# Graph attention over 8192 entities on eight cores: five tiles of the last segment masked by VectorE without a score product, entities in the adjacency queue, one bank of denominators

## The chip, the cores and the metric

The kernel runs on the 8 cores of one Trainium2 chip. Each core has 1024 of the 8192 rows; entities and weights are repeated, and no core talks to another. The time is that of the slowest core in device microseconds; over the runs shown it is a median.

## What is computed

```python
Wh = x @ W; We = entities @ W
scores = (Wh @ a1)[:, None] + (We @ a2)[None, :]      # s_i + t_j
e = where(scores > 0, scores, 0.2 * scores)
e = where(adj > 0, e, -9e15)
h = softmax(e, axis=1) @ entities + x                 # 8192 x 8192, entities 8192 x 64
out = layernorm(x + elu(h))
```

adj is an int32 matrix of 8192 x 8192 with few ones. The scores are a sum of a number per row, s, and one per entity, t; the exponential and the product with the entities (64 columns) are done for every pair.

## The kernel before

The entities stand on the partitions, 127 to a tile (partition 96 is left for a guard row), 65 tiles; the 1024 rows of a core are the columns. The tiles are in five segments of 2, 10, 12, 17 and 24 (first tiles 0, 2, 12, 24, 41). Nothing bounds the scores in advance, so each segment has a guard per row, made of the largest t among the row's neighbours in the segment.

**Codes and guards (VectorE).** The adjacency comes through GpSimd's DMA queue (L383) as int32 and lands as bf16, in 19 pieces: tiles 0-1, 2-4, 5-9, 10-11, 12-14, 15-17, 18-19, 20-22, 23, 24, then mostly five at a time. find_code (L768) makes of a tile a code, edge times a shifted t. find_largest (L784) takes the maximum over pairs of tiles, fold_largest (L792) folds the two halves. TensorE turns the result (turn_largest, L549), make_guard (L804 to L812) works the guard beta out, TensorE spreads it as a row (spread_beta, L557), and ScalarE keeps the row in bf16 (L435). Everything of a segment must have been coded before its guard; no score of the segment is made before it. LEADS says how many tiles ahead of a segment its maxima are turned: after tiles 1, 9, 18 and 36. steps_to_guard is the list of VectorE's steps, and the loop over k gives out a share of them per tile. The entities come in two parts (tiles 0-23 and 24-64) through SP's queue, the second (1312 KB) once the third adjacency piece has landed (L351, L345). find_t (L712 to L719) makes t of a part; for the second part it stands whole among the steps of segment 2, ahead of the code of tile 20. find_w (L732 to L748) then makes shifts and biases; the codes of tiles from 24 on need them.

**Tiles.** A tile goes one of two ways. On ScalarE (BY_ACT): relu (L412) writes into a PSUM slot of two banks, TensorE adds the score product, two matmuls with score_weights (L577), and ScalarE takes the exponential (L419). On VectorE: TensorE makes the product into the empty slot, VectorE adds with one scalar_tensor_tensor (make_expo, L826), ScalarE takes the exponential (L422). ON_ACT is the share of ScalarE's way. The first tiles of a segment get the guard row by two more matmuls (L583); for the others SP copies the row into partition 96 of the codes (L360). weigh (L597) multiplies the probabilities by the entities, fp32, two tiles behind the score; add_up (L613) sums them per column once a pair of tiles is complete, with a weight column of ones. All this is in one order on TensorE, the list USES, which also rotates the three PSUM slots among tiles and the small products.

**Denominators.** In segment 4, pairs 0 to 4, 7 and 8 (ADDED) are not summed by TensorE: GpSimd's queue adds them with accumulating DMAs onto three tiles (L390, L394), which add_up_sums (L623) sums at the end. At each segment's end ScalarE evicts both accumulators (L442, L449), TensorE turns both (L630, L639), ScalarE keeps them (L453, L455). The joins (L882 to L910) and the tail (L938 on) are VectorE's. GpSimd adds the entity tiles for rows without any edge (L379), one per accumulating DMA.

**Rings.** The probabilities of a pair have a slot; four pairs are in the ring, eight in the last segment.

## Time and profile before

| | us |
|---|---|
| median of 3 runs (200.77 to 202.32) | 201.56 |
| the profiled execution | 200.64 |
| its span, slowest core (196.7 to 199.1 over the cores) | 199.1 |
| PE busy | 151.5 (76%) |
| ACT busy | 136.0 (68%) |
| DVE busy | 129.9 (65%) |
| POOL busy | 32.8 (16%) |
| HBM read | 36.49 MB |

Busy time is summed over instructions of an engine, overlaps left out; idle time of an engine that nothing waits for costs nothing. In a row of the timeline the two first numbers are start and duration in us, and a bracket names the idle time before the instruction and what ended it. PE is TensorE, DVE VectorE, ACT ScalarE, POOL GpSimd.

### The profile page before, as it was taken

The page shows a single profiled execution, that of the slowest core. Times are in us where ns is not written, and L with a number is a line of the kernel's source. Part 1 is how long each engine was busy: PE and PEld are TensorE (multiplying, and loading weights), DVE is VectorE, ACT ScalarE, POOL GpSimd, SP SyncE. Part 2 cuts the span into 40 slices and gives each one's busy share as a digit, 9 for nine tenths or more (in the row PEclk, how much of TensorE's full clock was granted, in tenths as well). Part 3 has the DMA queues.
Part 4 walks back from the last instruction along what each step waited for, and adds up shares of the span by engine and source line. Part 5 has one row for each costly group of instructions (what it writes and reads, how often), then busy time and mean ns, then how long its engine had stood idle before and what let it go on. Part 6 is the DMA issues. An engine that isn't in the chain of part 4 may idle for free.

```text
span 199.1 us, 2870 instructions; the slowest of 8 cores (196.7 to 199.1 us)
## 1 busy us (share of the span) xinstructions
PE 151.5 (76%) x785; PEld 39.2 (20%) x785; DVE 129.9 (65%) x255; ACT 136.0 (68%) x144; POOL 32.8 (16%) x51
## 2 busy tenths in 40 slices
PE   1405340289997699969999999899999989999700
PEld 0104100211312122312213212221133212222200
DVE  3296679648997897978948695731224494760494
ACT  2003124278897988767999998779899999994210
POOL 7940000000000000000000000000587733600000
PEclk9999999999999999999999999999999999999975
DMA  4999999999999999999999500000579994990001
GB/s 61 200 168 174 163 173 229 222 175 174 184 165 180 173 164 179 178 177 166 186 169 175 106 0 0 0 2 11 211 194 188 195 199 87 193 208 5 3 0 54
DMA packets 5738, 27.34 MB, mean 137 GB/s; under 512 B 892, under 2 KB 986, under 8 KB 4442
## 3 DMA queue, kind: packets, MB, share of 16 engines
q0 software_dynamic: 4752, 24.38, 68.2%
q1 hardware_dynamic: 826, 2.77, 5.6%
q8 instruction: 7, 0.11, 0.2%
q14 instruction: 9, 0.07, 0.2%
q10 hardware_dynamic: 144, 0.00, 0.0%
HBM read 36.49 MB, written 0.26 MB: 185 GB/s over the span
## 4 chain that ended last, share of the span: by engine, by line
PE 45%; DMA 21%; DVE 18%; issue 10%; ACT 2%; POOL 2%; DVEq 1%; another core or an unknown queue 0%; ACTq 0%; POOLq 0%
DMA mask<-adj 21%; PE acc L597 20%; PE z L577 11%; PE acc_den L613 8%; DVE largest L784 4%; DVE mask L768 3%; POOL mask L383 2%; DVE t_raw L716 2%; DVE largest L712 2%; PE z L583 1%; ACT probs L419 1%; DVE largest L792 1%; PE z L549 1%; PE z L630 1%; PE acc_den L623 1%
## 5 line engine op out<-in xcount | busy, mean ns | idle before, releaser
L412 ACT ACTIVATE z<-s_row,t 128x1024 f32<-128x1024 f32 x48 | 53.5, 1114 | 9.1 <-DVE t_max L804 6.0
L597 PE MATMUL acc<-probs,ent_sb 128*64 128x512 f32 x204 | 54.7, 624 | 0.2 <-ACT probs L422 0.2
L419 ACT ACTIVATE probs<-z,t 128x1024 f32<-128x1024 f32 x39 | 42.9, 1108 | 10.0 <-PE z L577 5.8
L577 PE MATMUL z<-mask,score_weights 128*128 128x512 bf16 x130 | 39.4, 396 | 4.4 <-ACT beta_row L435 3.8
L768 DVE TENSOR_SCALAR mask<-mask,w_col 128x1024 bf16<-128x1024 bf16 x65 | 28.9, 481 | 10.1 <-DMA mask<-adj 9.6
L784 DVE TENSOR_TENSOR largest<-largest,mask 128x2048 bf16<-128x2048 bf16 (+1 forms) x24 | 28.7, 1197 | 0.7 <-DVE mask L768 0.5
L613 PE MATMUL acc_den<-probs,ones 128*1 128x512 f32 x188 | 25.8, 591 | 0.0
L826 DVE SCALAR_TENSOR_TENSOR probs<-s_row,t_neg,z 128x1024 f32<-128x1024 f32 x12 | 15.3, 1278 | 15.0 <-PE z L577 15.0
L390 POOL DMA_DIRECT2D mask<-mask x3 | 1.7, 556 | 129.2 <-ACT mask L419 127.8
L422 ACT ACTIVATE probs<-probs,t_col 128x1024 f32<-128x1024 f32 x12 | 13.7, 1145 | 6.5 <-DVE probs L826 6.5
L577 PEld LDWEIGHTS z<-mask,score_weights 128*128 128x128 bf16 x130 | 8.7, 98 | 42.2 <-issue 40.0
L597 PEld LDWEIGHTS acc<-probs,ent_sb 128*64 128x64 f32 x204 | 10.7, 136 | 22.2 <-issue 22.2
L549 PE MATMUL z<-ident_bf,largest 128*128 128x128 bf16 x40 | 3.8, 254 | 14.3 <-DVE largest L792 14.3
L597 PE MATMUL acc<-mask,ent_sb 128*64 128x512 f32 x56 | 14.4, 612 | 0.1
L826 DVE SCALAR_TENSOR_TENSOR mask<-s_row,t_neg,z 128x1024 f32<-128x1024 f32 x5 | 6.4, 1279 | 11.1 <-PE z L583 8.3
L379 POOL TENSOR_TENSOR largest<-largest,ent_sb 128x320 f32<-128x320 f32 x11 | 12.8, 1163 | 0.0
L464 ACT ACTIVATE s_row<-z 128x1024 f32<-128x1024 f32 x1 | 1.0, 1025 | 14.8 <-PE z L533 14.8
L383 POOL DMA_DIRECT2D mask<-adj x19 | 10.2, 630 | 0.3 <-issue 0.3
L419 ACT ACTIVATE mask<-z,t 128x1024 f32<-128x1024 f32 x9 | 9.9, 1101 | 0.3 <-PE z L583 0.3
L804 DVE TENSOR_REDUCE t_max<-z 128x8 f32<-128x1024 f32 x5 | 6.1, 1225 | 5.1 <-PE z L549 5.1
L394 POOL DMA_DIRECT2D mask<-mask x7 | 6.6, 949 | 8.9 <-ACT mask L422 6.3
L583 PE MATMUL z<-beta_row,ones_bf 1*128 1x512 bf16 x36 | 7.6, 421 | 0.0
(116 smaller groups left out, 118.1 us busy)
## 6 DMA issues: line engine op xcount, KB each, us to landing
mask<-adj POOLq DMA_DIRECT2D x8, 1280.0 KB, 76.2
mask<-mask POOLq DMA_DIRECT2D x10, 512.0 KB, 4.9
mask<-adj POOLq DMA_DIRECT2D x4, 768.0 KB, 35.7
mask<-probs POOLq DMA_DIRECT2D x4, 512.0 KB, 7.4
mask<-adj POOLq DMA_DIRECT2D x3, 512.0 KB, 25.5
...
```

Of the source, the lines that this page charges most:

```text
L379: nc.gpsimd.tensor_tensor(ent_parts, before, ent_sb[:, k:k + CHUNK, :], ALU.add).then_inc(ent_added, 1)
L383: pool.dma_start(mask[:, at:end, :], adj[c, :, i:i + end - at, :]).then_inc(adj_in[q], 16)
L412: nc.scalar.activation(scores(u % Z_SLOTS), s8_row[:], ACT.Relu, bias=t_8[:, k:k + 1]).then_inc(relu_made, 1)
L419: ins = nc.scalar.activation(probs_of(k), scores(slot), ACT.Exp, bias=t_2[:, k:k + 1])
L422: ins = nc.scalar.activation(probs_of(k), probs_of(k), ACT.Exp, bias=t_col[:, k:k + 1])
L577: mm = pe.matmul(z[:, slot, half], score_weights[:], mask[:, k, half_cols(half)], start=not BY_ACT[k], stop=True, skip_group_check=True)
L583: mm = pe.matmul(z[:, slot, half], ones_bf[at:at + 1, :], beta_row[at:at + 1, s % 2, :], start=False, stop=True, skip_group_check=True)
L597: mm = pe.matmul(acc[half * F:(half + 1) * F, :], ent_sb[:, k, :], probs_of(k)[:, half_cols(half)], start=(k == FIRST[s]), stop=(k == FIRS ...
L613: mm = pe.matmul(acc_den[at:at + 1, :], ones[:, 0:1], probs_of(q)[:, half_cols(half)], start=(PAIR[q] == FIRST_ADDED_UP[s]), stop=True, sk ...
L768: nc.vector.tensor_scalar(mask[:, k, :], mask[:, k, :], 0.0, w_col[:, k:k + 1], ALU.is_gt, ALU.mult).then_inc(code_made, 1)
L784: nc.vector.tensor_tensor(to, before, mask[:, first:last + 1], ALU.max).then_inc(largest_made, 1)
L826: nc.vector.scalar_tensor_tensor(out=probs_of(k), in0=s8_row[:], scalar=t_neg8[:, k:k + 1], in1=scores(Z_OF[k]), op0=ALU.max, op1=ALU.add) ...
```

## The change

- **Setup.** s (find_s) is made behind the first segment's codes, not before; its row is spread behind the first turn of maxima. Biases are made behind the first guard. Both tiles of segment 0 go to ScalarE.
- **LEADS** become 1, 7, 6, 6: the maxima are turned after tiles 1, 5, 18 and 35.
- **Entities.** The second part is a DMA of GpSimd's queue, behind the piece with tiles 20 to 22 and ahead of that with tile 23.
- **find_t** of that part is cut into blocks, given out one per tile behind the guard of segment 2; its minimum is turned by a use of its own behind tile 9. Codes of tile 24 and on come behind it.
- **Plain tiles.** Tiles 45, 49, 53, 57 and 61 have no score product and no PSUM slot. VectorE takes max(s, -t) plus the guard row (fp32, kept once by keep_row), and then the minimum with code plus t_edge: a pair without an edge gets a value far below. ScalarE's exponential follows. ON_ACT of the last segment is 0.7: 13 tiles by ScalarE's way, 6 by VectorE's, 5 plain (before 15 and 9).
- **Denominators.** One bank for all segments: the weights are `pick[:, s, :]`, five columns of which one is ones, so segment s adds to row s of its group. No eviction, turn or keeping of denominators until the end; the join of the five is in the tail. Pairs 4 to 6 of segment 3 (tiles 32 to 37) are added by DMA too, onto two more tiles.
- **Ring.** Five pairs in segment 3; the slot used longest ago is taken.

```diff
-ON_ACT = [0.34, 1, 0.67, 0.75, 0.6]
-LEADS = [1, 3, 6, 5]
+ON_ACT = [0.6, 1, 0.67, 0.75, 0.7]
+LEADS = [1, 7, 6, 6]
-T_AT = [0, 20]
+MIN_AT = [0, -3]
-ENT_AFTER_PIECE = [0, 2]
+ENT_AFTER_PIECE = [0, 7]
-ADDED_PAIRS = [0, 1, 2, 3, 4, 7, 8]
-ACCUMULATORS = 3
-LATE_PAIRS = 4
+ADDED_PAIRS = [[], [], [], [4, 5, 6], [0, 1, 2, 3, 4, 7, 8]]
+ACCUMULATORS = [0, 0, 0, 2, 3]
+LATE_PAIRS = [0, 0, 0, 1, 4]
+PLAIN = [[], [], [], [], [4, 8, 12, 16, 20]]
+ROW_AT = 1
+PLAIN_AHEAD = 1
...
+                for part in range(1, PARTS):
+                    if q == ENT_AFTER_PIECE[part]:
+                        tiles = slice(T_PARTS[part], T_PARTS[part + 1])
+                        pool.dma_start(ent_sb[:, tiles], ent[:, tiles]).then_inc(ent_in[part], 16)
...
+            def keep_row(s, slot):
+
+                act.wait_ge(row_spread, WITH_PLAIN.index(s) + 1)
+                nc.scalar.activation(guard_rows[s], scores(slot), ACT.Copy).then_inc(row_kept, 1)
...
-                if pair[0] == FIRST[s] and s > 0:
-                    pe.wait_ge(den_evicted, s)
                 for q in pair:
                     for half in range(HALVES):
                         at = (SLOT[q] % 2 * HALVES + half) * P // 4
-                        mm = pe.matmul(acc_den[at:at + 1, :], ones[:, 0:1], probs_of(q)[:, half_cols(half)],
-                                       start=(PAIR[q] == FIRST_ADDED_UP[s]), stop=True, skip_group_check=True)
+                        mm = pe.matmul(acc_den[at:at + S, :], pick[:, s, :], probs_of(q)[:, half_cols(half)],
+                                       start=(PAIR[q] == 0), stop=True, skip_group_check=True)
...
+            def spread_row(s, slot):
+
+                pe.wait_ge(beta_row_made, s + 1)
+                for half in range(HALVES):
+                    at = (2 + half) * P // 4
+                    mm = pe.matmul(z[:, slot, half], ones_bf[at:at + 1, :], beta_row[at:at + 1, s % 2, :],
+                                   start=True, stop=True)
+                mm.then_inc(row_spread, 1)
...
+            def make_plain(k):
+
+                dve.wait_ge(row_kept, WITH_PLAIN.index(SEG[k]) + 1)
+                if k >= FIRST[SEG[k]] + ROW_TILES[SEG[k]]:
+                    dve.wait_ge(beta_in[SEG[k]], 16 * HALVES)
+                dve.wait_ge(t_ready, 2 * T_PART[k] + 2)
+                wait_probs_free(dve, k)
+                nc.vector.scalar_tensor_tensor(out=probs_of(k), in0=s8_row[:], scalar=t_neg8[:, k:k + 1],
+                                               in1=guard_rows[SEG[k]], op0=ALU.max, op1=ALU.add).then_inc(plain_step, 1)
+                dve.wait_ge(plain_step, NTH[k] + 1)
+                nc.vector.scalar_tensor_tensor(out=probs_of(k), in0=mask[:, k, :], scalar=t_edge[:, k:k + 1],
+                                               in1=probs_of(k), op0=ALU.add, op1=ALU.min).then_inc(plain_made, 1)
...
+                if k == begin[s] and s > 0:
+                    make_guard(s)
+                    if s + 1 < S and T_PART_OF[s + 1] > T_PART_OF[s]:
+                        part = T_PART_OF[s + 1]
+                        t_blocks_left = [(part, n) for n in range(len(T_BLOCKS[part]) + 1)]
...
+                if k + PLAIN_AHEAD < KT and IS_PLAIN[k + PLAIN_AHEAD]:
+                    make_plain(k + PLAIN_AHEAD)
+                if k - 1 in MIN_USES:
+                    part = MIN_USES[k - 1]
+                    for block_of in t_blocks_left:
+                        find_t(*block_of)
+                    t_blocks_left = []
+                    keep_min(part, USES.index((MIN, part)) % Z_SLOTS)
+                    find_w(part)
+                    shift_s(part)
+                    find_biases(part)
+                if len(t_blocks_left) > 1:
+                    find_t(*t_blocks_left.pop(0))
+                    if len(t_blocks_left) == 1:
+                        find_t(*t_blocks_left.pop(0))
```

## Rows read from the trace of the kernel before

**Rows 1.** Spans and mean granted clock of two cores.

```profile
core 1: 199.1 us, clock 0.982
...
core 7: 198.7 us, clock 0.983
```

**Rows 2.** Busy time in stretches of core 1: PE, PEld, DVE, ACT, POOL; PEclk; DMA share; GB/s.

```profile
26.00:42.00 16.00, 3.81 (x22) 1.40 (x20) 12.52 (x21) 5.90 (x6) 0.00 (x0) 1.00 1.02 207
...
42.00:54.00 12.00, 12.00 (x54) 2.39 (x54) 9.23 (x11) 9.85 (x11) 0.00 (x0) 1.00 1.05 174
...
141.00:156.00 15.00, 14.94 (x68) 4.35 (x69) 4.23 (x4) 13.91 (x16) 11.34 (x14) 1.00 0.81 199
...
156.00:185.50 29.50, 28.71 (x140) 6.05 (x136) 15.94 (x25) 24.77 (x25) 9.09 (x11) 1.00 0.74 139
```

**Rows 3.** TensorE's timeline of core 1: start, duration, line, idle before.

```profile
51.15 1.04 PE L613 MATMUL acc_den<-probs,ones 128*1 128x512 f32 x8
...
62.63 0.61 PE L549 MATMUL z<-ident_bf,largest 128*128 128x128 bf16 x8 [1.14 <-DVE largest L792]
...
86.89 0.61 PE L549 MATMUL z<-ident_bf,largest 128*128 128x128 bf16 x8 [1.88 <-DVE largest L792]
...
126.46 0.61 PE L549 MATMUL z<-ident_bf,largest 128*128 128x128 bf16 x8 [0.95 <-DVE largest L792]
```

**Rows 4.** VectorE in the timeline of core 1.

```profile
26.36 0.88 DVE L768 TENSOR_SCALAR mask<-mask,w_col 128x1024 bf16<-128x1024 bf16 x2 [2.56 <-DMA mask<-adj]
...
48.79 1.22 DVE L712 TENSOR_TENSOR largest<-ent_sb,wa 128x1024 f32<-128x1024 f32 x1
...
55.99 0.49 DVE L768 TENSOR_SCALAR mask<-mask,w_col 128x1024 bf16<-128x1024 bf16 x1
...
59.70 0.48 DVE L768 TENSOR_SCALAR mask<-mask,w_col 128x1024 bf16<-128x1024 bf16 x1
...
65.35 0.17 DVE L812 TENSOR_SCALAR beta<-guard_b 128x8 bf16<-128x8 f32 x1
...
67.04 2.07 DVE L768 TENSOR_SCALAR mask<-mask,w_col 128x1024 bf16<-128x1024 bf16 x5
...
121.31 1.28 DVE L826 SCALAR_TENSOR_TENSOR probs<-s_row,t_neg,z 128x1024 f32<-128x1024 f32 x1 [1.94 <-PE z L577]
...
123.64 0.48 DVE L768 TENSOR_SCALAR mask<-mask,w_col 128x1024 bf16<-128x1024 bf16 x1
```

**Rows 5.** Tile 23's DMA in the view of L383: core 1, and core 7's landing.

```profile
L383 POOL DMA_DIRECT2D mask<-adj x1: 613/613/613, 6.4 to 6.4; - x1
...
DMA to landing us min/median/max: 47.9/47.9/47.9
...
DMA to landing us min/median/max: 45.5/45.5/45.5
```

**Rows 6.** TensorE's first pair of the long run; a stretch of the tail (columns of rows 2).

```profile
41.17 1.01 PE L577 MATMUL z<-mask,score_weights 128*128 128x512 bf16 x2 [0.94 <-ACT beta_row L435]
...
192.00:194.00 2.00, 0.00 (x0) 0.00 (x0) 1.88 (x16) 0.00 (x0) 0.00 (x0) 0.52 0.00 0
```

**Rows 7.** Pieces of the chain (start, duration, what); a group by form.

```profile
92.33 1.01 PE acc L597 x4
...
93.34 0.97 PE acc_den L613 x8
...
94.31 0.54 PE z L577 x2
...
182.15 1.27 PE acc_den L623 x10
...
L412 ACT ACTIVATE z<-s_row,t 128x1024 f32<-128x1024 f32 x48 | 53.5, 1114 | 9.1 <-DVE t_max L804 6.0 <-ACT s_row L464 0.2
```

**Rows 8.** L900 and L379 by themselves: duration in ns, least, median, most.

```profile
L900 DVE TENSOR_TENSOR mask<-mask x3: 692/693/1778, 164.4 to 169.7; 128x512 f32<-128x512 f32 x3
...
L379 POOL TENSOR_TENSOR largest<-largest,ent_sb x11: 875/1158/1473, 142.1 to 169.5; 128x320 f32<-128x320 f32 x11
```

384 lines of the change are left out of this document (239 added, 145 removed).

## The prediction, written before the result was known

> **What bounds the kernel now.** I read the spans of the cores first [rows 1]: core 1 sets the time with 199.1 us, core 7 is next with 198.7. The profiled execution took 200.64 us, 1.5 more than its span; the median of the runs shown is 201.56. I work out a difference in us on the trace and add it to the median.
>
> The busy time by stage comes second [rows 2]. Up to 42 us TensorE has little to do (3.81 busy of 16). From 42 us on it is nearly full: 12.00 of 12 up to 54, 28.71 of 29.5 in the last stretch; between 141 and 156 ScalarE is nearly as full as TensorE (13.91 of 15). So the end is set by when segment 1 can start, by TensorE's own work after that, and by what makes it stop in between. Its stops are in the third view, TensorE's timeline [rows 3]: each time it turns the column maxima of a segment (L549) it has waited for VectorE's fold: 1.14 us behind tile 9, 1.88 behind tile 18, 0.95 behind tile 36 (and, in the same view at 69.25, 1.83 for the guard row of segment 2).
>
> What VectorE does before those folds is the fourth view [rows 4]: find_t of the second entity part (L712, L716, L719) takes 48.79 to 55.99, 7.20 us; then come the last codes of segment 2, the fold, the guard up to 65.52, the shifts up to 67.04 and the codes of segment 3 up to the fold before 86.89. The landings are the fifth [rows 5]: the piece with tile 23 was issued at 6.4 and landed 47.9 us later on core 1 (54.3) and 45.5 later on core 7 (51.9). VectorE took tile 23 at 59.70 only, so today that landing delays nothing.
>
> **The early part: LEADS 3 to 7, entities in the adjacency queue, find_t behind the guard.** TensorE is now to turn segment 2's maxima after tile 5, not tile 9. It is in order, so scores of tile 6 and all behind wait for the fold, and the fold needs tile 23. TensorE comes to that point at 52.1 today (end of L613 at tile 5 [rows 3]); tile 1 goes to ScalarE, so VectorE has one L826 less ahead of guard 1 and the point comes 1.2 us sooner, 50.9. The new order of the setup (find_s behind the codes) makes the first guard about 1.5 us earlier; the codes of tiles 5 to 9 wait for their landing at 26.3 all the same [rows 4], so I cost it at nothing; without that cover it would gain those 1.5 us.
>
> When does tile 23 land? Its piece is behind piece 7 and now behind the 1312 KB of entities, that went through SP's queue beside it. In 26:42 the DMAs moved 207 GB/s x 16 us = 3.3 MB, of which 1.34 were entities; at the 174 GB/s of 42:54 the other 1.97 MB take 11.3 us, so the entities displaced 4.7 us of adjacency [rows 2]. In the new place they cost between 3.9 us (at the rate at which the adjacency is read, twice what it writes) and 7.7 us (1.34 MB at 174 GB/s). I take the same 4.7, as all the bytes ahead of tile 23 are the same, so L, its landing, is as now: 51.9 to 54.3, middle 53.0. The Trainium skill, "Trainium Kernel Development and Optimization", section Key Constraints, says that the DMAs of all queues run on the same 16 engines and interleave. By that rule only the order changes and L stays; the sum by the upper bound would put L at 56.
>
> From L on, step by step, all by rows 3 and 4: the turn (L549) starts 2.98 us after the landing (0.16 from a landing to its code, 2.82 from the last code at 123.64 to L549 at 126.46). With L = 53.0 TensorE stands from 50.9 to 56.0, 5.1 us. Its clock: before the first long run a score pair took 1.01 us at 41.17, against 0.54 in the steady stretch [rows 7], and the matmuls ran so for 3.8 us, up to 45.0 (the granted clock reads 1.00 there, so the durations must serve); behind the last matmul, which ends before 190, the granted clock falls to 0.52, the 1.2 GHz level [rows 6]. So after 5 us of standing I take the slow rate once more, 1.9 us lost and 0.4 on the turn. The Trainium skill, "TensorE: Matmul & The Clock Gate", Part 1, has the idle array falling back to 1.2 GHz; the trace agrees by those rows, and without that loss the next sum would be 1.1 us less.
>
> Tile 6 is scored at L+3.8. Tiles 6 to 9 cost 4 x 0.54 + 4 x 1.01 + 2 x 0.97 [rows 7] and 0.35 for L557, plus 1.9 (the small ones are from the same chain as rows 7: L557 0.34, L583 0.32, L639 0.44, L630 0.59): TensorE comes to the minimum's turn at L+14.2. VectorE: guard 2.89 after the turn's start, then find_t 7.20: L+13.1, hidden behind that. Then 0.9 for the minimum's turn and its reduction, 1.7 for shifts and biases (1.58 now, one operation more): codes of segment 3 start at L+16.8. They took 19.85 us to L549, of which 1.06 was a DMA wait that has gone: 18.8. The turn for segment 3 starts at L+35.6; TensorE itself, with 19.6 us of work for tiles 10 to 18 (nine scores, four rows, nine L597, four L613, one L639), arrives at L+34.3. With L = 53.0 that is 88.6 against 86.89: **+1.7 us** (core 1's L gives +3.0, core 7's +0.6). Each us of L is a us of time. The stops of 1.14, 1.83 and 1.88 go, but one of 5.1 and a slow start come.
>
> **Segment 3.** One bank of denominators takes away a turn of four (L630, 0.59), and on ScalarE L449 (0.59) and L455 (0.18) per segment [rows 7]. The wider weights (5 columns against 1 in the same group of 32) I cost at nothing: L613 with 1 column has 8 instructions in 0.97, L597 with 64 has 4 in 1.01, so it is the moving side that takes the time; if the groups of four no longer ran together it would be four times 0.97. Pairs 4 to 6 are no longer added by TensorE, 3 x 0.97. But the turn for segment 4 now stands after tile 35, and the fold follows VectorE's L826 of tile 35: that one starts 1.2 us behind its score (120.09 to 121.31), and one maximum, the fold and the way to L549 take 3.4 more, 4.6 in all. TensorE, with pair 4's 0.97 gone, is there after 0.97 + 1.87 = 2.8 and waits 1.8 instead of 0.95. So: -0.59 -0.97 +0.85 -1.94, and +0.35 for the guard row spread in segment 4 (L583, 0.32): **-2.3**. Bounds: -3.9 if nothing is given back, 0 if ScalarE is the limit (its ACT tiles take two activations, 2.15 from start to start, the DVE ones 1.05, by L412 [rows 7]; so 1.9 per tile against TensorE's 1.55 without the sum and 2.03 with it). The pairs' six DMAs start near 113; the page's GB/s is at 0 behind 115, such a DMA takes 4.9 to 7.4 us there, and its slot is used again 8 pairs later, so nothing waits for them.
>
> **Segment 4, tiles 41 to 51.** Now 135.36 to 156.72, 21.4 us; ScalarE has 7 x 2.15 + 4 x 1.05 + 1.95 of evictions (0.60 + 0.59 + 0.59 + 0.18) = 21.2, so it is the bound there. After: 6 ACT tiles, 5 others, and 1.03 + 0.6 + 0.57 for keep_row, L442 and L453: 20.35. The plain tiles cost VectorE 2 x 1.28 (price of L826; below: 0.48, the price of L768, above: 2.75, see next), 5 of them 12.8, against 3 L826 fewer. Tile 45 is made behind the L826 of tile 44, so ScalarE may wait for it some 0.3. **-0.6**, bounds -2.5 (TensorE's sum) and +1.0.
>
> A plain tile reads two tensors of SBUF, L826 reads one and PSUM. Where GpSimd was adding entity tiles (L379), VectorE's two-input operations stood: the one L900 that met it took 1.78, the others 0.69 [rows 8]. The Trainium skill, "SBUF — State Buffer", has it that an operation of VectorE with two SBUF inputs and one of GpSimd block one another; the rows agree. By them a plain operation can wait up to 1.47, the longest L379; the 12 additions lie between 139.8 and 171. For tile 45 it would cost ScalarE up to 1.7 us; for the others VectorE is tiles ahead. I take none of it beyond the 0.3.
>
> **Tiles 52 to 64.** TensorE-bound, 28.0 us. Three scores go (3 x 0.48), two more partial sums come (8 instructions of L623 at 1.27 for ten: 1.0): **-0.5**, bounds -1.5 and +1.0. Tail: five operations for four up to the reciprocal, at 0.27 each: **+0.3**.
>
> Sum: 1.7 - 2.3 - 0.6 - 0.5 + 0.3 = -1.4. **201.56 - 1.4 = 200.2 us**; for the profiled execution's own 200.64, 199.2.
>
> **Rivals.**
> *Tile 23 late (slower).* At the upper bound of the entities' price L is 56 (57.3 by core 1's landing); the time rises with L: 203.2 to 204.5, 203.8 in the middle. It equals that of before at L = 54.4 and is 1% slower at 56.4. For it: the adjacency's rate never was above 174 with this queue alone. Against it: the bytes are the same. 0.20.
> *No long wait.* If the entities let tile 23 pass beside them, so that it lands near 49.5 (VectorE's other codes of the segment, 12 and 5 maxima from 38.3 on, are done by then), the turn starts at 52.5 and TensorE stops for 1.6 us, about the stops of now, with no slow start. VectorE's chain without the 1.1 us of that start then gives L + 34.5 = 84.0, 2.9 ahead of now instead of 1.7 behind: 200.2 - 4.6 = 195.6. For it: in 26:42 two queues moved more than one. 0.20.
> *ScalarE takes the gain.* The pairs' 1.94 shrinks to 0.5, tiles 41 to 51 give 0: 200.2 + 1.4 + 0.6 = 202.2; the plain tiles then pay for nothing. For it: 13.91 of 15 busy; against it: the wait at the turn lets ScalarE catch up. 0.18.
> *The forecast*, own range 198.5 to 201.9: 0.42.
>
> A measurement of this kernel tells about 1% from no change. Faster (below 199.5): the second rival's 0.20 and 0.17 of the forecast. Slower (above 203.6): half of the first rival, and 0.12 of the forecast and the third for bounds that fall together (clock, port, ScalarE). Within 1%: 0.41. The range leaves about half of the second rival out below and half of the first above: 195.8 to 203.8.
>
> **What would show it.** Right: L549 for segment 2 at 55 to 57 with a wait of 3 us or more, score pairs of about 1 us behind it; the wait at segment 3 under 1 us, at segment 4 near 1.8; last add_up about 1.8 us earlier. Wrong: tile 23 landing outside 51 to 55, a wait under 2 us at tile 5, L613 groups above 1.0 us, ScalarE waiting over 1 us for a plain tile.

## The result, and the profile after

The changed kernel takes 204.26 us (median of 4 runs, 203.63 to 205.05) against 201.81 us of the kernel before beside it: ratio **1.0127**, 95% interval 1.0093 to 1.016. It is slower by 1.3%; the prediction was 200.2. The profiled execution has 203.63 us with a span of 202.1, so the difference from the one before (200.64) is 3.0 us, in the span.

The spans of the cores answer to [rows 1]; core 0 is the slowest now.

```profile
core 0: 202.1 us, clock 0.963
...
core 7: 199.9 us, clock 0.917
```

The busy time of the stages answers to [rows 2]: first the changed kernel's core 0.

```profile
42.00:54.00 12.00, 8.69 (x42) 1.38 (x38) 5.39 (x9) 6.31 (x7) 0.00 (x0) 1.00 1.04 223
141.00:156.00 15.00, 13.31 (x60) 3.54 (x58) 9.99 (x8) 13.25 (x15) 11.37 (x15) 1.00 0.76 198
126.92:190.60 63.68, 58.32 (x282) 13.94 (x283) 38.35 (x53) 51.52 (x52) 25.17 (x29) 1.00 0.73 149
```

Then the kernel before on its core 1, the whole last stage alone (from the turn of segment 4's maxima to the last turn of sums; the last row above is the same stage).

```profile
126.46:188.22 61.76, 60.01 (x298) 14.37 (x299) 27.05 (x48) 51.38 (x53) 21.86 (x26) 1.00 0.57 121
```

TensorE has 1.7 us less to do in this stage, and yet the stage is 1.9 us longer: it stands for 5.4 us instead of 1.8. The two stages do not begin at the same tile: the turn of segment 4's maxima stands behind tile 36 before and behind tile 35 now. From tile 41's score (135.36 before, 135.79 now) to the last turn of sums, the same tiles in both, it is 52.86 us before and 54.81 now, with TensorE busy for 51.11 and 49.80. Over the stage VectorE has 11.3 us more; ScalarE has as much as before. TensorE's timeline on core 0 answers to [rows 3]:

```profile
49.65 1.04 PE L686 MATMUL acc_den<-probs,pick 128*5 128x512 f32 x8
56.12 1.01 PE L624 MATMUL z<-ident_bf,largest 128*128 128x128 bf16 x8 [5.43 <-DVE largest L901]
56.92 1.06 PE L652 MATMUL z<-mask,score_weights 128*128 128x512 bf16 x2
...
67.72 0.65 PE L601 MATMUL z<-ident,part_min 128*128 128x128 f32 x4
...
89.49 0.61 PE L624 MATMUL z<-ident_bf,largest 128*128 128x128 bf16 x8 [1.24 <-DVE largest L901]
...
126.92 0.61 PE L624 MATMUL z<-ident_bf,largest 128*128 128x128 bf16 x8 [1.73 <-DVE largest L901]
...
152.38 1.08 PE L672 MATMUL acc<-mask,ent_sb 128*64 128x512 f32 x4 [0.44 <-ACT mask L489]
...
157.73 1.08 PE L672 MATMUL acc<-mask,ent_sb 128*64 128x512 f32 x4 [0.66 <-ACT mask L485]
```

VectorE's timeline answers to [rows 4] (L877 is find_code, L810 find_t, L819 the minimum, L948 and L951 the first and the second operation of a plain tile):

```profile
53.29 0.49 DVE L877 TENSOR_SCALAR mask<-mask,w_col 128x1024 bf16<-128x1024 bf16 x1 [4.08 <-DMA mask<-adj]
...
59.42 1.23 DVE L810 TENSOR_TENSOR largest<-ent_sb,wa 128x1024 f32<-128x1024 f32 x1
...
66.45 0.20 DVE L805 TENSOR_REDUCE part_min<-t_raw 128x1 f32<-128x41 f32 x1
68.48 0.29 DVE L819 TENSOR_REDUCE t_min<-z 128x1 f32<-128x128 f32 x1 [1.83 <-PE z L601]
...
146.55 1.71 DVE L951 SCALAR_TENSOR_TENSOR mask<-mask,t_edge 128x1024 f32<-128x1024 bf16 x1
...
151.49 1.70 DVE L951 SCALAR_TENSOR_TENSOR mask<-mask,t_edge 128x1024 f32<-128x1024 bf16 x1
...
159.55 2.08 DVE L951 SCALAR_TENSOR_TENSOR probs<-mask,t_edge,probs 128x1024 f32<-128x1024 bf16 x1
```

ScalarE's timeline shows the copy of the guard row (L510, keep_row) and who waits for the first plain tile, and GpSimd's what ran beside it:

```profile
141.11 1.01 ACT L510 ACTIVATE mask<-z 128x1024 f32<-128x1024 f32 x1
...
148.36 1.15 ACT L485 ACTIVATE mask<-mask,t_raw 128x1024 f32<-128x1024 f32 x1 [1.47 <-DVE mask L951]
```

```profile
145.75 1.43 POOL L434 TENSOR_TENSOR largest<-largest,ent_sb 128x320 f32<-128x320 f32 x1
```

**The stages.** Four points on TensorE's timeline part every run: the turns of maxima of segments 2, 3 and 4 and the last turn of sums. Per kernel, least to most over the eight cores, in us, with its timed ratio. The columns are: segment 2's turn and segment 3's turn (points in time), then how long from segment 3's turn to segment 4's, and from there to the last turn of sums.

| kernel | ratio (95%) | turn 2 | turn 3 | 3 to 4 | 4 to last |
|---|---|---|---|---|---|
| before | 1 | 61.3-62.6 | 84.5-86.9 | 39.6 | 61.8 |
| changed | 1.0127 (1.0093-1.016) | 54.3-56.1 | 87.3-89.5 | 37.4 | 63.7 |
| e1 | 1.0062 (1.0025-1.0099) | 51.3-53.0 | 84.4-87.5 | 37.9-40.3 | 63.7 |
| e2 | 1.0070 (1.0041-1.0099) | 54.6-57.6 | 87.8-91.0 | 37.4 | 62.9 |
| e3 | 1.0113 (1.0074-1.0152) | 54.0-57.6 | 87.0-91.0 | 39.2 | 62.4 |
| e4 | 1.0267 (1.0231-1.0304) | 54.7-57.1 | 87.5-90.5 | 37.4 | 66.2 |
| e5 | 1.0101 (1.0079-1.0123) | 60.8-63.1 | 85.9-90.1 | 37.4-38.4 | 63.7 |
| e6 | 1.0015 (0.9993-1.0036) | 60.7-63.1 | 87.1-89.7 | 37.4-38.5 | 62.9 |
| e7 | 1.0035 (1.0013-1.0057) | 51.8-53.6 | 85.4-88.1 | 37.5-38.9 | 63.7 |
| e8 | 1.0063 (1.0038-1.0087) | 55.3-57.3 | 88.9-90.5 | 37.4-37.5 | 62.4 |
| e9 | 1.0000 (0.9974-1.0027) | 60.3-61.9 | 84.2-87.2 | 37.4-39.0 | 63.7 |
| e10 | 0.9916 (0.9901-0.9931) | 60.4-61.9 | 84.8-86.6 | 37.4-37.7 | 62.9 |
| e11 | 1.0085 (1.0051-1.012) | 54.3-57.1 | 86.8-90.1 | 37.4 | 63.7 |
| e12 | 0.9924 (0.9899-0.9949) | 60.2-61.7 | 84.5-87.0 | 37.4-39.0 | 62.4 |
| e13 | 1.0123 (1.0078-1.0169) | 55.6-58.6 | 88.7-91.8 | 37.4 | 63.7 |
| e14 | 1.0014 (0.9982-1.0045) | 52.3-54.3 | 86.0-88.8 | 37.7-40.2 | 62.9 |
| e15 | 1.0026 (0.9999-1.0053) | 61.2-63.3 | 86.0-88.0 | 37.4-39.0 | 63.0 |
| e16 (e10 again) | 0.9906 (0.9875-0.9937) | 60.2-62.1 | 84.8-86.2 | 37.4-38.2 | 62.9 |
| e17 (e15 again) | 0.9984 (0.996-1.0009) | 60.3-62.2 | 84.2-87.0 | 37.4-37.8 | 63.0 |
| e18 | 0.9867 (0.9833-0.99) | 60.6-62.1 | 85.3-86.8 | 37.4-37.5 | 61.8 |

Turn 2 stands behind tile 5 in the rows changed, e1 to e4, e7, e8, e11, e13 and e14, behind tile 9 in the others. Turn 4 stands behind tile 36 in the row before and behind tile 35 in all others, so the last two columns of the row before are not for the same tiles as those of the others. In the last column the cores of most kernels agree to 0.1 us (most apart: 0.37 in e8, 0.26 in the changed kernel, where the middle core is given); the turns of segments 2 and 3 differ by 1 to 4 us between the cores of one kernel, with the landings of the adjacency and with stops. So a tenth counts in the last column and not in the turns.

A ratio is against the kernel before, timed in the same series. Between series it moves a little: e10 and its repetition e16 differ by 0.1%, e15 and e17 by 0.4%. So a few tenths of a percent between two series say little by themselves, and are read here together with the stages. Slowest core against slowest core, the changed kernel's 3.0 us are +2.60 (89.49 less 86.89) - 2.14 + 1.92, and +0.62 behind the last turn (11.50 for 10.88).

### The profile page after: what moved, and what is told of

Same layout as the page of the kernel before. It is cut to its first block, busy times and chain, and to the rows that moved or that the text cites. A ratio compares the mean times of both kernels' runs of the same rounds, so it can differ in the third digit from the quotient of the medians.

```text
span 202.1 us, 2783 instructions; the slowest of 8 cores (199.9 to 202.1 us)
## 1 busy us (share of the span) xinstructions
PE 149.1 (74%) x749; PEld 39.0 (19%) x749; DVE 140.2 (69%) x264; ACT 133.4 (66%) x136; POOL 38.7 (19%) x58
## 4 chain that ended last, share of the span: by engine, by line
PE 39%; DMA 23%; DVE 18%; issue 12%; ACT 4%; POOL 3%; DVEq 1%; ACTq 0%; POOLq 0%
DMA mask<-adj 23%; PE acc L672 17%; PE z L652 9%; PE acc_den L686 7%; DVE mask L877 3%; POOL mask L438 2%; DVE largest L893 2%; ACT probs L489 2%; DVE mask L1018 1%; DVE probs L937 1%; DVE mask L937 1%; PE acc_den L699 1%; PE z L658 1%; PE z L624 1%; PE z L714 1%
## 5 line engine op out<-in xcount | busy, mean ns | idle before, releaser
L479 ACT ACTIVATE z<-s_row,t 128x1024 f32<-128x1024 f32 x47 | 52.2, 1114 | 17.3 <-DVE t_max L913 14.2
L672 PE MATMUL acc<-probs,ent_sb 128*64 128x512 f32 x188 | 51.6, 635 | 1.6 <-ACT probs L489 1.3
L489 ACT ACTIVATE probs<-z,t 128x1024 f32<-128x1024 f32 x37 | 40.6, 1104 | 7.7 <-PE z L658 5.1
L652 PE MATMUL z<-mask,score_weights 128*128 128x512 bf16 x120 | 37.7, 403 | 5.6 <-ACT beta_row L505 4.0
L877 DVE TENSOR_SCALAR mask<-mask,w_col 128x1024 bf16<-128x1024 bf16 x65 | 28.3, 482 | 9.4 <-DMA mask<-adj 9.2
L448 POOL DMA_DIRECT2D mask<-probs x2 | 1.2, 612 | 109.3 <-ACT probs L489 109.0
L686 PE MATMUL acc_den<-probs,pick 128*5 128x512 f32 x156 | 21.7, 593 | 0.0
L672 PE MATMUL acc<-mask,ent_sb 128*64 128x512 f32 x72 | 18.3, 609 | 1.9 <-ACT mask L485 0.7
L937 DVE SCALAR_TENSOR_TENSOR probs<-s_row,t_neg,z 128x1024 f32<-128x1024 f32 x9 | 11.5, 1278 | 9.0 <-PE z L652 8.4
L652 PEld LDWEIGHTS z<-mask,score_weights 128*128 128x128 bf16 x120 | 8.1, 100 | 40.2 <-issue 38.8
L672 PEld LDWEIGHTS acc<-probs,ent_sb 128*64 128x64 f32 x188 | 10.1, 138 | 22.8 <-issue 22.8
L937 DVE SCALAR_TENSOR_TENSOR mask<-s_row,t_neg,z 128x1024 f32<-128x1024 f32 x4 | 5.1, 1281 | 10.8 <-PE z L658 8.2
L492 ACT ACTIVATE probs<-probs,t_col 128x1024 f32<-128x1024 f32 x9 | 10.3, 1145 | 2.6 <-DVE probs L937 2.6
L452 POOL DMA_DIRECT2D mask<-probs x6 | 5.8, 972 | 10.7 <-ACT probs L489 5.6
```

What stands on the lines that cost most here:

```text
L452: pool.dma_start(to, probs_of(k), accum_op=ALU.add).then_inc(den_added[SUM_OF[k]], 16)
L479: nc.scalar.activation(scores(u % Z_SLOTS), s8_row[:], ACT.Relu, bias=t_8[:, k:k + 1]).then_inc(relu_made, 1)
L489: ins = nc.scalar.activation(probs_of(k), scores(slot), ACT.Exp, bias=t_2[:, k:k + 1])
L492: ins = nc.scalar.activation(probs_of(k), probs_of(k), ACT.Exp, bias=t_col[:, k:k + 1])
L652: mm = pe.matmul(z[:, slot, half], score_weights[:], mask[:, k, half_cols(half)], start=not BY_ACT[k], stop=True, skip_group_check=True)
L672: mm = pe.matmul(acc[half * F:(half + 1) * F, :], ent_sb[:, k, :], probs_of(k)[:, half_cols(half)], start=(k == FIRST[s]), stop=(k == FIRS ...
```

## The experiments

**e1: the entities behind tile 23's piece.**

```diff
-ENT_AFTER_PIECE = [0, 7]
+ENT_AFTER_PIECE = [0, 8]
```

> The changed kernel with one number different: the second entity part stands one piece later in GpSimd's queue, behind the piece with tile 23. Theory 'the landing of tile 23 sets segment 2's guard, and TensorE's stop behind tile 5 goes through to the end': tile 23 lands about 4.7 us earlier (53.1 to near 48.4), VectorE takes it at 49.3, segment 2's L624 starts near 52.1 instead of 56.1 with a wait of 1 to 2 us instead of 5.4, score pairs behind it take 0.6 us and not 1.06, codes of segment 3 start near 65 instead of 70.8, segment 3's L624 near 84.5 instead of 89.5; time 199.3 us, ratio to the kernel before 0.988. Rival 'later waits take it back, the plain tiles are what costs': L624 of segment 3 moves, the end does not follow by more than 1 us; 203.3 or more, ratio 1.008 or more.

1.0062. The wait at tile 5 fell from 3.6-5.4 to 0.65-2.4 us, segment 2's turn came 2.7 us sooner (middle core), segment 3's 2.2. Tile 23 landed 4.5 us sooner (47.6 for 52.1, middle core), as expected; VectorE takes its code directly behind other codes on every core, so the turn now waits for VectorE's own work, and the 2.7 us are less than the landing was worth. But part of the gain is given back: TensorE now stands for 1.3 to 3.4 us ahead of segment 3's turn, and on three cores (1, 3 and 7) matmuls behind that stop run at half speed. TensorE, core 7 of e1:

```profile
87.51 1.01 PE L624 MATMUL z<-ident_bf,largest 128*128 128x128 bf16 x8 [3.44 <-DVE largest L901]
88.32 1.06 PE L652 MATMUL z<-mask,score_weights 128*128 128x512 bf16 x2
89.31 1.98 PE L672 MATMUL acc<-probs,ent_sb 128*64 128x512 f32 x4
91.21 1.89 PE L686 MATMUL acc_den<-probs,pick 128*5 128x512 f32 x8
```

The same four took 0.61, 0.60, 1.08 and 1.04 in the changed kernel at 89.49 and behind. This core needs 40.3 us to segment 4's turn where the changed kernel needs 37.4: 2.8 us lost, and it is the slowest. The ratio lies between the theory's 0.988 and the rival's 1.008: the place of the entities is half of the loss (0.65 of 1.27%), not all of it.

**e2: no plain tiles.**

```diff
-ON_ACT = [0.6, 1, 0.67, 0.75, 0.7]
+ON_ACT = [0.6, 1, 0.67, 0.75, 0.6]
-PLAIN = [[], [], [], [], [4, 8, 12, 16, 20]]
+PLAIN = [[], [], [], [], []]
```

> The changed kernel without plain tiles: none in the last segment, ScalarE's share there back at 0.6 (15 tiles by ScalarE, 9 by VectorE, as before), no guard row kept. Theory 'the plain tiles cost more than their score products': the stretch from tile 41's score to tile 52's goes back from 22.9 to about 21.2 us, no wait of ScalarE for L951; time 202.7 us, ratio 1.005. Rival 'they pay as forecast (scores and activations saved, only the early wait costs)': 1.1 us slower than the changed kernel, 205.4, ratio 1.018.

1.0070, and the last stage 62.91 for 63.67 us. As the theory had it, the plain tiles cost more than their score products save: 0.8 us of the stage.

**e3: GpSimd's entity sums ahead of segment 3's added pairs.** A scratch of their own, and all 12 additions behind `beta_made` of segment 3.

```diff
...
+            pool.wait_ge(beta_made, S - 1)
+            for k in range(CHUNK, KT, CHUNK):
+                sum_tiles(k)
...
-            pool.wait_ge(beta_made, S)
-            ent_tiles_left = list(range(CHUNK, KT, CHUNK))
+            ent_tiles_left = []
...
```

> The changed kernel with GpSimd's twelve entity additions (L434) moved ahead of the denominators' DMAs, behind segment 3's guard, on a tile of their own: no GpSimd tensor operation is left in segment 4. Theory 'the plain tiles are slow because two SBUF inputs meet GpSimd's additions': L951 takes 1.28 five times (now 1.71, 1.70, 2.08, 1.28, 1.28), L1013, L1018 and L1023 lose their 0.7 to 2.7 us too, ScalarE's first wait for L951 falls from 1.47 to about 1.0; time 203.5, ratio 1.009. Rival 'tile 45 is late because it stands behind tile 44's L937 on VectorE': durations fall but the end moves by 0.2 us at most, ratio 1.012.

1.0113: the last stage is 1.3 us shorter, the one ahead of it 1.8 longer. All five L951 (L955 here) take 1.28 now, on core 7:

```profile
L955 DVE SCALAR_TENSOR_TENSOR mask<-mask,t_edge x4: 1283/1284/1285, 149.8 to 179.7; 128x1024 f32<-128x1024 bf16 x4
L955 DVE SCALAR_TENSOR_TENSOR probs<-mask,t_edge,probs x1: 1283/1283/1283, 162.4 to 162.4; 128x1024 f32<-128x1024 bf16 x1
```

So what made them dear is GpSimd's work. Moved, it slows VectorE in segment 3 instead, and there operations with one input from SBUF too: five codes take 4.53 us, 2.07 in the changed kernel and before [rows 4], and a maximum (L897) takes 1.70 to 1.89 for 1.22. VectorE, core 7 of e3:

```profile
93.87 4.53 DVE L881 TENSOR_SCALAR mask<-mask,w_col 128x1024 bf16<-128x1024 bf16 x5
```

TensorE then stands for ScalarE (0.50 and 0.92 us on this core).

**e4: pairs 4 to 6 of segment 3 on TensorE.**

```diff
-ADDED_PAIRS = [[], [], [], [4, 5, 6], [0, 1, 2, 3, 4, 7, 8]]
-ACCUMULATORS = [0, 0, 0, 2, 3]
+ADDED_PAIRS = [[], [], [], [], [0, 1, 2, 3, 4, 7, 8]]
+ACCUMULATORS = [0, 0, 0, 0, 3]
```

> The changed kernel with the pairs 4 to 6 of segment 3 summed by TensorE again (no DMA adds them, three partial sums at the end instead of five). Theory 'TensorE is the bound there': its wait at segment 4's L624 falls from 1.73 to about 0.9, two more sums of 0.97 stand before tile 41 and the end loses 1.0 of partial sums: 1.1 us slower, 205.4, ratio 1.018. Rival 'ScalarE is the bound there, so the sums cost nothing': the end comes 0.5 to 1.0 us earlier, 203.5, ratio 1.009.

1.0267, more than either had. From segment 3's turn to segment 4's it takes 37.4 like the others; the last stage is 66.2. There the first plain tiles met GpSimd far worse (VectorE, ScalarE, TensorE of core 7):

```profile
147.19 2.08 DVE L948 SCALAR_TENSOR_TENSOR mask<-s_row,t_neg,mask 128x1024 f32<-128x1024 f32 x1
...
149.37 2.65 DVE L951 SCALAR_TENSOR_TENSOR mask<-mask,t_edge 128x1024 f32<-128x1024 bf16 x1
...
152.11 1.15 ACT L485 ACTIVATE mask<-mask,t_raw 128x1024 f32<-128x1024 f32 x1 [3.60 <-DVE mask L951]
...
153.41 1.22 PE L672 MATMUL acc<-mask,ent_sb 128*64 128x512 f32 x4 [2.00 <-ACT mask L485]
```

Behind the stop of 2.00 us TensorE runs at half speed for some matmuls on all cores but core 2 (on core 1 1.97 for 1.08). So this run does not price the pairs; e15 to e17 do.

**e5: the early part undone.** LEADS 3, entities in SP's queue, find_t whole ahead of tile 20's code. The minimum kept a use of its own.

```diff
-LEADS = [1, 7, 6, 6]
+LEADS = [1, 3, 6, 6]
-ENT_AFTER_PIECE = [0, 7]
+ENT_AFTER_PIECE = [0, 2]
...
+                    if k == 20:
+                        for n in range(len(T_BLOCKS[1]) + 1):
+                            steps_to_guard.append((find_t, (1, n)))
...
```

> The changed kernel with its early part taken back: the maxima of segment 2 turned after tile 9 again, the entities in SP's queue behind the third piece, find_t of the second part whole ahead of the code of tile 20. Segment 3, segment 4 with its plain tiles, and the one bank of denominators stay. Theory 'the early part is the larger loss': the turn for segment 3 comes back from 89.5 to about 86.9, nothing else moves, 2.6 us less than the changed kernel's 204.3: 201.7, ratio 1.000. Rival 'the later stages take it back' (as they did when the entities alone were put behind tile 23, which removed 4.5 us of waiting and gave 1.3 us): 203.0, ratio 1.006.

1.0101, nearly nothing gained, where the theory had 1.000 and the rival 1.006, and not for the rival's reason: segment 2's turn is back at 61.7 (before 61.9), but segment 3's comes 26.6 us behind it (middle core) where it was 23.5. ScalarE's timeline, core 0:

```profile
58.37 1.12 ACT L479 ACTIVATE z<-s_row,t 128x1024 f32<-128x1024 f32 x1
63.66 1.12 ACT L479 ACTIVATE z<-s_row,t 128x1024 f32<-128x1024 f32 x1 [4.18 <-DVE t_max L913]
```

The relu of tile 11 waits for the slot that holds the maxima. With a use more in the rotation of three slots (maxima, minimum, tile 10, tile 11) tile 11 gets the maxima's slot; before, it was tile 12. By itself this costs little. On cores 3, 6 and 7 segment 3's turn comes 25.0 to 25.3 us behind segment 2's. On the other five it comes 26.6 to 27.0 us behind it: there TensorE, having stood 2.40 us for the guard row, goes on at half speed, and VectorE waits for it. TensorE and VectorE, core 0; on core 7 the same products and sums take 0.39 and 1.08, and L937 waits 0.80:

```profile
70.66 0.60 PE L658 MATMUL z<-beta_row,ones_bf 1*128 1x512 bf16 x2
71.19 1.97 PE L672 MATMUL acc<-probs,ent_sb 128*64 128x512 f32 x4
...
78.42 1.28 DVE L937 SCALAR_TENSOR_TENSOR probs<-s_row,t_neg,z 128x1024 f32<-128x1024 f32 x1 [2.33 <-PE z L658]
```

**e6: e5 without plain tiles.**

> The same, and no plain tiles besides (share of ScalarE's way 0.6 again in the last segment). What is left of the change is segment 3's added pairs, LEADS 6 ahead of the last segment, the one bank of denominators and the new setup. Theory 'the two losses add up': 1.000 less the 0.6% that the plain tiles alone cost: 0.994, 200.6 us. Rival 'one bound stands behind both, so that the second repair gives nothing': as without the second repair, 1.000.

1.0015, 0.86% under e5: the plain tiles' price again, on top of the other loss. The expected 0.994 was reckoned from 1.000 for e5, which came out at 1.0101.

**e7: e1 with TensorE kept busy ahead of segment 3's turn.**

```diff
             def turn_largest(s, slot):
+                for n in range({3: 8}.get(s, 0)):
+                    pe.matmul(z[:, slot, 0], score_weights[:], mask[:, FIRST[s] - 7, half_cols(0)], start=True, stop=True)
```

> The kernel with the entities behind tile 23's piece, and 8 matmuls (128x512, bf16, into the slot of the turn, nobody reads them) between tile 18's work and the turn of segment 3's maxima, where TensorE otherwise stands for 2.1 to 3.4 us and then runs its next pairs at 1.0 instead of 0.54 us. They take 1.9 us of the wait. Theory 'the slow stretch behind the stop costs the time': the run behind the turn comes 1.6 to 2.8 us sooner and the slowest core loses its 203.0: ratio about 0.995 (without them 1.006). Rival 'the stop itself is the price': 1.006 as before, and the pairs' durations do not matter.

1.0035, between the two, in another series than e1. Every turn of segment 3 takes 0.61 now, and the worst core needs 38.9 us from it to segment 4's turn for 40.3. The slow stretch was worth some 0.3%, not 1.1%; as e1 is of another series, that is no more than a size.

**e8: the changed kernel without 11 of GpSimd's 12 entity sums.**

```diff
-            ent_tiles_left = list(range(CHUNK, KT, CHUNK))
+            sum_tiles(CHUNK)
...
```

> The changed kernel with 11 of GpSimd's 12 additions of entity tiles left out (the sum for rows without an edge is then not the sum over all entities; no row here lacks an edge). Theory 'the plain tiles are dear because VectorE's two-input operations stand while GpSimd adds': L951 goes from 1.7 and 2.1 us to 1.28, ScalarE's waits for it vanish, segment 4 is 1.3 us shorter: 203.0, ratio 1.006. Rival 'their place in ScalarE's order is what costs': L951 at 1.28, but the stops of TensorE for ScalarE at tiles 45 to 53 stay, ratio 1.012.

1.0063, last stage 62.35 us: 1.3 less, as the theory had it, 0.4 of it ahead of tile 52's score (31.4 us behind segment 4's turn for 31.8) and 0.9 behind. On core 3 (L947 is L951):

```profile
L947 DVE SCALAR_TENSOR_TENSOR mask<-mask,t_edge x4: 1283/1284/1287, 147.5 to 177.4; 128x1024 f32<-128x1024 bf16 x4
L947 DVE SCALAR_TENSOR_TENSOR probs<-mask,t_edge,probs x1: 1285/1285/1285, 160.1 to 160.1; 128x1024 f32<-128x1024 bf16 x1
```

The rival has its part too. ScalarE's wait for the first plain tile stays, at 1.04 us for 1.47 (core 3):

```profile
148.90 1.15 ACT L481 ACTIVATE mask<-mask,t_raw 128x1024 f32<-128x1024 f32 x1 [1.04 <-DVE mask L947]
```

And TensorE's four stops of 0.4 to 0.7 us at tiles 45 to 51 stay, the last of them here:

```profile
158.28 1.08 PE L668 MATMUL acc<-mask,ent_sb 128*64 128x512 f32 x4 [0.66 <-ACT mask L481]
```

What the plain tiles cost without GpSimd is read from tile 41's score to tile 52's, in e2 (core 7, no plain tiles) and then in e8 (core 3; columns of [rows 2]):

```profile
137.34:159.03 21.69, 21.11 (x94) 5.16 (x95) 5.38 (x6) 20.06 (x22) 13.37 (x17) 1.00 0.78 180
```

```profile
136.76:159.29 22.53, 20.22 (x91) 5.01 (x91) 10.42 (x14) 21.03 (x23) 6.01 (x9) 1.00 0.74 173
```

The stretch is 0.84 us longer, and ScalarE is busy for 0.97 more and idle for as long (1.63 and 1.50). It starts 18 activations of tiles in both between these two scores (seven relus and eleven exponentials in e2, six and twelve in e8); what e8 has on top is the copy of the guard row, 1.01 us. ScalarE waits in e2 as well, 1.26 us for TensorE. So the wait for the first plain tile does not come on top; the copy does, and nothing of ScalarE's work is saved up to tile 52. This is read from two traces; no run leaves the copy out alone.

**e9: e5, and the minimum shares the slot of segment 2's maxima, as before.**

```diff
-            if k in MIN_USES:
-                USES.append((MIN, MIN_USES[k]))
...
             def turn_largest(s, slot):
+                if s + 1 < S and T_PART_OF[s + 1] > T_PART_OF[s]:
+                    spread_min(T_PART_OF[s + 1], slot)
+                    pe.wait_ge(min_kept, T_PART_OF[s + 1] + 1)
...
+                if s == 2:
+                    steps_to_guard.append((keep_min, (1, USES.index((LARGEST, 2)) % Z_SLOTS)))
...
```

> The kernel with the early part undone (1.0101), with one thing more taken back: the minimum of the second part has no use of its own in the rotation of the three PSUM slots, it is spread into the slot of segment 2's maxima ahead of them, as in the kernel before. Theory 'the extra use is what kept the loss': with it the rotation reaches the slot of the maxima one tile sooner, ScalarE's relu of tile 11 waits 4.2 us for t_max and TensorE comes to segment 3's turn at 88.1 on the middle core instead of 85.2; without it the turn comes at 85 to 86 and the ratio falls by 1.2 to 1.4%: about 0.997. Rival 'the longer setup and biases of VectorE are what kept it' (shifts and biases take 2.33 us there against 1.58): ratio 1.007 or more.

1.0000, between the theory and the rival. Segment 3's turn is 24.8 us behind segment 2's, 1.8 less than in e5, and the wait of ScalarE is gone (core 0):

```profile
57.59 1.12 ACT L477 ACTIVATE z<-s_row,t 128x1024 f32<-128x1024 f32 x1
58.65 1.10 ACT L487 ACTIVATE probs<-z,t 128x1024 f32<-128x1024 f32 x1
59.84 1.12 ACT L477 ACTIVATE z<-s_row,t 128x1024 f32<-128x1024 f32 x1
```

So the use in the rotation, with the slow stretch that follows its stops on five cores of e5, cost 1.0% in the old order. The edit also lets VectorE keep the minimum ahead of the fold instead of behind the guard; on core 0 that is 0.3 us of the 1.8 (from the turn to the codes of segment 3, 5.2 us for 5.5). The early part as a whole, this use included, is the 1.3% between e9 and the changed kernel.

**e10: e9 without plain tiles.**

> The same without plain tiles (ScalarE's share 0.6). What is left: segment 3's pairs by DMA, LEADS 6 ahead of the last segment, one bank of denominators. If the losses add up, 0.997 less the 0.86% that the plain tiles cost between the two kernels with the early part undone: 0.988, 200.0 us. Rival, TensorE is no longer what bounds the last segment once it comes there 3 us earlier: 0.995.

0.9916: faster than both kernels. It lies as far from the theory's 0.988 as from the rival's 0.995; but from the 1.0000 that e9 measured, 0.86% less is 0.9914, so the two losses add up.

**e11: the changed kernel with TensorE kept busy at tile 5** (14 matmuls, as in e7 with `{2: 14}`).

> The changed kernel with 14 matmuls (128x512, bf16, read by nobody) ahead of the turn of segment 2's maxima, 3.4 us of the 3.6 to 5.4 that TensorE stands there. The prediction priced the slow stretch behind that stop at 1.9 us of TensorE's work plus 0.4 on the turn. Theory 'it costs what was priced': the pairs behind the turn take 0.54 instead of 1.06, and segment 3's turn comes 1 to 2 us sooner: ratio 1.003 to 1.008. Rival 'VectorE's find_t sets the time there, so the slow stretch is hidden': the pairs get faster, the turn for segment 3 does not move by more than 0.5, ratio 1.010 to 1.013.

1.0085. On six of eight cores the turn takes 0.61 for 1.01, and segment 3's turn stands 32.5 us behind it for 33.0: 0.4 us on the middle core. The rival had the mechanism (find_t sets the time there); the ratio lies between what the two gave, 1.008 and 1.010, and its interval reaches into both.

**e12: e9 without GpSimd's entity sums**, plain tiles in.

> The kernel of e9, plain tiles in, with 11 of GpSimd's 12 additions of entity tiles left out (they matter only for rows without an edge). Between this and e10 stands what a plain tile costs where GpSimd leaves VectorE alone. Theory 'their whole price is the meeting with GpSimd': as fast as e10 or faster, since 2.6 us of TensorE's scores are gone (0.985 to 0.988). Rival 'most is their wait in ScalarE's order and the guard row kept for them': 0.990 to 0.994, between e9 and e10.

0.9924. Last stage 62.35 against e10's 62.91: five plain tiles that meet nobody save 0.6 us there, with 2.6 us of scores gone, and in the time no difference from e10 can be told. The ratio is the rival's: without GpSimd's sums the plain tiles are still not worth their scores. e12 leaves GpSimd's sums out and e10 does not; no run is without both.

**e13: the changed kernel with the minimum in the slot of segment 2's guard**, that use at tile 9; no extra use.

```diff
...
                     elif kind == BETA:
                         spread_beta(q, slot)
+                        if q == 2:
+                            spread_min(1, slot, 1)
...
```

> The changed kernel with the minimum turned into the free half of the slot that spreads segment 2's guard, and that use moved from tile 7 to tile 9; so the rotation has no extra use, and the turn after tile 5 with its wait for tile 23 stays. Theory 'the extra use costs here as in the old order': segment 3's turn comes 1 to 2 us sooner on each core (32.9 us behind segment 2's turn on the middle core now): ratio 1.003 to 1.006. Rival 'here find_t and VectorE's codes set the turn, so the use is hidden': still 32.5 to 33 us, ratio 1.010 to 1.013.

1.0123, the rival: segment 3's turn is 33.2 us behind segment 2's (33.0 with the extra use). In the change's own order the use is hidden; there the landing and find_t behind the guard set the time.

**e14: the new order repaired** (e1, e13's slot, no plain tiles).

> The new order of the early part with all repairs: entities behind tile 23's piece, the minimum in the guard's use, no plain tiles. To be held against e10 (0.9916), which has the old order and is the same from segment 3 on. Theory 'an early turn of segment 2 helps once its wait is gone': segment 2's turn at 52, segment 3's at 84 instead of 85.8: 0.985. Rival 'VectorE's codes of segment 3 cannot start before find_t is done, about 66.5 us in either order': segment 3's turn at 85 to 86 with a stop of 2 to 3.5 us ahead of it on some cores and a slow stretch behind: 0.992 to 0.998.

1.0014: the rival's mechanism, at a ratio above its range. VectorE on core 7:

```profile
65.57 0.29 DVE L821 TENSOR_REDUCE t_min<-z 128x1 f32<-128x128 f32 x1 [1.15 <-PE z L601]
...
67.89 2.07 DVE L879 TENSOR_SCALAR mask<-mask,w_col 128x1024 bf16<-128x1024 bf16 x5
...
72.70 0.49 DVE L879 TENSOR_SCALAR mask<-mask,w_col 128x1024 bf16<-128x1024 bf16 x1 [1.22 <-DMA mask<-adj]
```

The codes of segment 3 start at 67.89; in the kernel before it was 67.04 [rows 4] (middle core: 66.7 for 66.3). An early turn of segment 2 moves TensorE forward, but find_t, minimum and shifts stand behind it on VectorE, and what TensorE gains it stands for (0.7 to 3.5 us at one turn, 1.5 to 3.3 at the other). On six of the eight cores matmuls behind segment 3's turn then run at half speed, and on the middle core it takes 39.0 us to segment 4's turn for 37.5 in e10. Against e10 the new order costs 1.0%.

**e15: e10 with pairs 4 to 6 of segment 3 on TensorE** (e4's edit).

> e10 with pairs 4 to 6 of segment 3 summed by TensorE again. Theory 'their worth is what TensorE saves less what their two partial sums cost': 3 x 0.97 us, of which 0.97 fills the stop at the last turn, so 1.94, less 8 matmuls of the partial sums at the end, 0.97: e10 plus 1.0 us: 0.996. Rival 'they are worth the 1.4% of the earlier run': 1.005.

1.0026, between the two, in another series than e10. Tile 41 is scored 10.1 us behind segment 4's turn for 8.9, so TensorE is 1.2 us later there; the last stage is 62.98 for 62.91. What the pairs free at its begin goes at its end, 0.97 of it to their partial sums. On three cores of e15, the slowest among them, matmuls behind segment 3's turn run at half speed (39.0 us to segment 4's turn on core 3); in e10 and e17 no core has that.

**e16 and e17: e10 and e15 side by side.**

> e10 once more, to be run beside e17: 0.9916 again within 0.3%; last stage 62.9 us on each core.

> e15 once more (e10 with pairs 4 to 6 of segment 3 summed by TensorE). Theory 'the pairs are worth what the stages show': 0.0 to 0.1 us over e16, so the same ratio within 0.3%. Rival 'the 1.1% between the calls is real': 1.0% above e16.

0.9906 and 0.9984. So the pairs are worth about 0.8%, 1.4 us by the medians (199.84, 201.24), and the last stage of the profiled executions shows 0.1 of it. The spans of these two differ by 0.6 us (198.0, 198.6), their times by 1.44. The rival was the nearer one. Where the rest is was not found; it stays open.

**e18: e10 with half of the last segment's tiles on VectorE's way.**

```diff
-ON_ACT = [0.6, 1, 0.67, 0.75, 0.6]
+ON_ACT = [0.6, 1, 0.67, 0.75, 0.5]
```

> e10 with half of the last segment's tiles on VectorE's way (ScalarE's share 0.5 instead of 0.6: 12 and 12 tiles for 15 and 9). A tile moved takes one activation of 1.1 us from ScalarE and gives VectorE 1.28. Theory 'ScalarE bounds tiles 41 to 51': it has some 1.2 of the 3 tiles in that stretch less, so the last stage goes from 62.91 to 61.5 to 62.2 and the ratio is 0.4 to 0.7% under e16's. Rival 'TensorE bounds it, with its own scores and sums': 62.9 and the same ratio, or more where VectorE's tile comes late.

**0.9867** (0.9833 to 0.99), the fastest of all. Last stage, core 3 of e10 and then of e18:

```profile
124.28:187.18 62.90, 60.36 (x293) 14.49 (x293) 27.07 (x46) 52.57 (x53) 24.43 (x29) 1.00 0.74 151
```

```profile
124.28:186.09 61.81, 59.49 (x292) 14.79 (x293) 28.68 (x49) 49.22 (x50) 24.38 (x29) 1.00 0.76 154
```

TensorE issues as many matmuls; ScalarE is busy 3.4 us less, and the stage is 1.1 us shorter. Tile 52's score comes 29.2 us behind segment 4's turn for 30.5 in e10. So ScalarE held tiles 41 to 51, as the theory had it (0.4% under e16, 61.8 us).

## Why the prediction was wrong

Forecast 200.2 us, measured 204.26, above the range's 203.8. Slower had a chance of 0.22. The forecast of -1.4 us became +3.0 in the profiled span. Of the 4.4 us between them 0.9 lie in the early part, 0.1 in segment 3, 2.2 in tiles 41 to 51, 0.9 in tiles 52 to 64 and 0.3 in the tail.

- **Early part, +1.7 predicted, +2.6 measured.** The steps came nearly as written, on core 0: tile 23 landed at 53.1 (53.0), the turn at L + 2.98 (56.12), tile 6 at L + 3.8 (56.92), the minimum's turn at 67.72 (67.2), the stops at 5.43 us (5.1) and 1.24. Half of the miss is there by the minimum's turn; the other half is VectorE's from that turn to the codes of segment 3: 2.6 us were given to it (0.9 and 1.7), it took 3.1 (67.72 to 70.80). The slow stretch was priced at 1.1 us of the sum, e11 shows 0.4. The entities' price held (tile 23 landed at 51.3 to 53.1, before at 50.4 to 54.3), but the piece's place was not free: e1's segment 2 turn is 2.7 us sooner. And the size of +1.7 is in part luck: it sets the middle landing, 53.0, against the turn of core 1, which had the latest landing. Like with like the same chain gave +3.0 for core 1, as the prediction says in brackets; measured are +2.6 between the slowest cores and +2.9 between the middle ones (88.06 for 85.14).
- **Segment 3, -2.3 predicted, -2.17 measured up to tile 41's score** (87.33 to 135.36 before, 89.93 to 135.79 after). Right in size. By tile 41 the pairs were worth 1.2 us (e15), and the wait at the turn was 1.73 (1.8). The prediction books the 0.97 that their partial sums give back under tiles 52 to 64.
- **Tiles 41 to 51, -0.6 predicted, +1.6 measured** (21.36 to 22.95). This is the step that failed. Without plain tiles the stretch takes 21.69 (e2), so they cost 1.26 us where they were to save. Two terms of the step were wrong.
  - *ScalarE's work.* The step gave ScalarE 21.2 us before, called it the bound there, and 20.35 after: a relu saved, the guard row's copy added. In the traces TensorE fills 21.26 of the 21.36 us before and ScalarE 20.04; after, ScalarE has 21.02. Between the two scores it starts as many activations with plain tiles as without (e8, e2), and the copy's 1.01 us come on top. So the term has +1.0 where -0.85 stood, and e8 against e2 shows 0.84 of the 1.26 with GpSimd out of the way.
  - *The meeting with GpSimd.* "For the others VectorE is tiles ahead" and "I take none of it beyond the 0.3" set it at nothing, although [rows 8] showed a two-input operation at 1.78 for 0.69 beside it; L951 took 1.71 and 1.70 for 1.28, and ScalarE waited 1.47 us for tile 45 where "some 0.3" were given. A wait of over 1 us was among the prediction's signs of being wrong. e8 puts the meeting at 0.4 of the 1.26. The Trainium skill, "SBUF — State Buffer", section "Who interferes with whom", says that a VectorE instruction with two SBUF inputs contends with a GpSimd instruction that reads SBUF; e3, e4 and e8 agree (1.28 alone, up to 2.65 beside it).
- **Tiles 52 to 64, -0.5 predicted, +0.35 measured.** Scores and partial sums are as said: without GpSimd's additions (e8) tile 52's score to the last turn takes 30.95 us for 31.50 before, -0.55. What failed is the same "none of it": tile 53's L951 took 2.08, and the meeting costs 0.9 us in this stretch.
- **Tail, +0.3 predicted, +0.6 measured.** The longer join of the denominators is 0.4: VectorE's first operation on the turned sums starts 1.52 us behind the last turn for 1.09 before. Another 0.3 is a stop of 0.46 us behind L1139, which e10 does not have; its tail is 11.1 us, the changed kernel's 11.5.

The third rival, "ScalarE takes the gain", named the engine that held tiles 41 to 51, as e18 shows for e10, and priced it at 202.2. It lacked the meeting with GpSimd (1.3) and the early part's extra 0.9. That these bring it to 204.4 is luck in part: it had the pairs' gain shrink by 1.4 us in segment 3, and up to tile 41 that stretch came out as forecast.

Taken apart by times, from the changed kernel by e9 and e10 to the kernel before: the early part +1.3%, the plain tiles +0.8%, what is left of the change -0.8% (e10; -0.9% in e16). These are differences of one chain, so that they add up shows nothing. The first two are also seen in the stages; of the -0.8%, the pairs are most by times (e16, e17), and where in the kernel that gain lies stays open.
